# Two rank stages of a low-rank layer run as one, into the two halves of the rank bank

**Profiler page.** One profiled execution on the slowest core, in us unless ns is written; L12 is line 12 of the kernel. 1 busy time (PEld: TensorE's weight loads), 2 busy tenths in 40 slices (PEclk: granted clock), 3 DMA queues, 4 the chain that ended last, 5 costly groups with the idle time before them and its releaser, 6 DMA issues.

```text
span 72.4 us, 1760 instructions
## 1 busy us (share of the span) xinstructions
PE 67.0 (92%) x715; PEld 50.3 (70%) x715; DVE 46.4 (64%) x70; ACT 51.1 (71%) x88; POOL 8.9 (12%) x24
## 2 busy tenths in 40 slices
PE   3999899999999999999999999999999999999900
PEld 1316486778768887778687886888788868878800
DVE  3229771839995589375965399258937596574830
ACT  0758999056997899189937996589928992775520
POOL 3004100840004000400022000400040002200000
PEclk9999999999999999999999999999999999999999
DMA  0999999999999999999999899727060707037494
GB/s 0 227 392 371 377 368 397 421 404 424 413 399 421 409 425 418 413 435 402 336 360 309 347 343 370 286 79 276 34 256 0 285 14 290 0 161 290 186 383 140
DMA packets 7063, 21.47 MB, mean 297 GB/s; under 512 B 784, under 2 KB 2448, under 8 KB 7056
## 3 DMA queue, kind: packets, MB, share of 16 engines
q1 hardware_dynamic: 6768, 21.11, 76.1%
q10 hardware_dynamic: 288, 0.26, 1.0%
HBM read 12.98 MB, written 8.39 MB: 295 GB/s over the span
## 4 chain that ended last, share of the span: by engine, by line
PE 84%; DMA 6%; SPq 2%; ACT 2%; issue 1%; DVE 1%; ACTq 0%
PE py L340 60%; PE py L412 12%; PE pz L395 11%; DMA raw<-packed 6%; SPq L137 2%; ACT py L219 1%; ACT x_hi L206 1%; SPq L145 1%; DVE raw L294 1%; ACT py L226 1%; ACTq L218 0%
## 5 line engine op out<-in xcount | busy, mean ns | idle before, releaser
L294 DVE TENSOR_TENSOR raw<-py,raw 128x512 f32<-128x512 f32 (+1 forms) x33 | 20.8, 669 | 9.1 <-ACT py L226 9.0
L340 PE MATMUL py<-x_hi,w_hi 128*128 128x512 f32 (+1 forms) x64 | 26.2, 410 | 0.4 <-ACT py L219 0.4
L226 ACT ACTIVATE py<-py 128x512 f32<-128x512 f32 (+1 forms) x33 | 17.5, 559 | 10.5 <-PE py L412 8.8
L340 PE MATMUL py<-x_lo,w_hi 128*128 128x512 f32 (+1 forms) x64 | 24.8, 387 | 0.0
L340 PE MATMUL py<-x_hi,w_lo 128*128 128x512 f32 (+1 forms) x64 | 24.5, 383 | 0.0
L275 DVE TENSOR_TENSOR x_lo<-raw,x_hi 128x1024 fp32r<-128x1024 f32 x12 | 14.6, 1220 | 5.5 <-ACT x_hi L211 5.5
L219 ACT COPY py<-bias 128x512 f32<-128x512 f32 (+1 forms) x31 | 16.7, 571 | 1.8 <-DVE raw L294 1.8
L340 PEld LDWEIGHTS py<-x_hi,w_hi 128*128 128x128 f32 x64 | 12.0, 188 | 4.6 <-ACT py L219 1.0
L211 ACT CAST x_hi<-raw 128x1024 fp32r<-128x1024 f32 x12 | 12.5, 1043 | 2.5 <-DMA raw<-packed 2.5
L340 PEld LDWEIGHTS py<-x_hi,w_lo 128*128 128x128 f32 x64 | 12.0, 188 | 2.7 <-issue 0.2
L340 PEld LDWEIGHTS py<-x_lo,w_hi 128*128 128x128 f32 x64 | 12.0, 188 | 2.1
(11 more groups left out here) (18 smaller groups left out, 9.2 us busy)
## 6 DMA issues: line engine op xcount, KB each, us to landing
raw<-packed SPq DMA_DIRECT2D x12, 768.0 KB, 8.4
outT<-raw SPq DMA_DIRECT2D x15, 512.0 KB, 5.1
raw<-packed SPq DMA_DIRECT2D x8, 256.0 KB, 4.5
raw<-packed SPq DMA_DIRECT2D x8, 128.0 KB, 4.8
w_raw<-wT ACTq DMA_DIRECT2D x2, 128.0 KB, 3.9
outT<-raw SPq DMA_DIRECT2D x1, 256.0 KB, 2.4
outT<-raw SPq DMA_DIRECT2D x2, 128.0 KB, 2.4
cond_fc<-bias_in SPq DMA_DIRECT2D x1, 129.0 KB, 4.2
```

The costliest lines, as they stand in the source:

```text
L226: nc.scalar.activation(y_of(u), y_of(u), ACT.Gelu).then_inc(gelu_done, 1)
L294: nc.vector.tensor_tensor(x, y_of(u), x, ALU.add).then_inc(added, 1)
L340: return nc.tensor.matmul(y_of(u), w[:, c, o * P:(o + 1) * P], x[g % XR][:, c * BANK + lo:c * BANK + hi], start=u < LATE_BIAS and (n, c) = ...
```

**Timings so far.**

| | before |
|---|---|
| median time | 74.16 us (74.11 to 74.58) |
| profiled execution's own time | 74.39 us |
| its span | 72.4 us |
| TensorE matmuls busy | 67.0 us, 92% of the span |
| ScalarE busy | 51.1 us, 71% |
| VectorE busy | 46.4 us, 64% |
| chain that ended last, TensorE's share | 84% |
| rank matmuls (L395) on that chain | 11% |

**Computes.**

```python
# x: (128, 64, 256), side: (128, 1, 256, 16), cond: (128, 256), W: (256, 256)
u = v = side
z1 = jnp.einsum('bfi,bir->bfr', x, v[:, 0]) / 256
z = jnp.einsum('bfr,bor->bfo', z1, u[:, 0]) / 16
y = jnp.einsum('bfi,oi->bfo', x, W) + fc_bias + z + cond[:, None, :]
out = x + jax.nn.gelu(y, approximate=False)
```

**Patch.** From the third round on, every second call of `ranks` makes the rank stages of two rounds, k and k+1: first round k's 32 tile matmuls into the first half of the bank `pz`, then round k+1's into the second half. It waits for the loads of all four groups of the two rounds, and for the mask of round k-1, and then raises `z_done` by two after the last matmul. The finish stage of an odd round then follows the main matmuls directly. `mask_z` reads the half that belongs to its round. The first two rounds are as they were.

```diff
--- before.py
+++ after.py
@@ -279,7 +279,7 @@
                 dve.wait_ge(z_done, k + 1)
                 if k >= 2:
                     dve.wait_ge(y_done, 4 * (k - 1))
-                nc.vector.tensor_tensor(z[k % 2][:, 0:2 * PAIR], pz[:, 0:2 * PAIR],
+                nc.vector.tensor_tensor(z[k % 2][:, 0:2 * PAIR], pz[:, k % 2 * 2 * PAIR:(k % 2 + 1) * 2 * PAIR],
                                         mask[:, :, :, :].rearrange("p g b f -> p (g b f)"),
                                         ALU.mult).then_inc(z_ready, 1)
 
@@ -381,21 +381,23 @@
                     last = unit(u)
                 last.then_inc(main_done, 1)
 
-            def ranks(k):
-                for g in (2 * k, 2 * k + 1):
+            def ranks(*rounds):
+                for g in range(2 * rounds[0], 2 * (rounds[-1] + 1)):
                     for piece in (("x0", "x1", "v") if g < EARLY else ("all",)):
                         pe.wait_ge(landed[g][piece], 16)
-                if k >= 1:
-                    pe.wait_ge(z_ready, k)
-                for layer in range(2):
-                    for c in range(C):
-                        for tile in range(TILES):
-                            g, pair = 2 * k + tile % 2, tile // 2 * 2 + layer
-                            at = c * BANK + pair * PAIR
-                            last = nc.tensor.matmul(pz[PR * tile:PR * (tile + 1), layer * PAIR:(layer + 1) * PAIR],
-                                                    v_of(g, c, pair), x_of(g)[:, at:at + PAIR],
-                                                    start=c == 0, stop=c == C - 1)
-                last.then_inc(z_done, 1)
+                if rounds[0] >= 1:
+                    pe.wait_ge(z_ready, rounds[0])
+                for k in rounds:
+                    for layer in range(2):
+                        for c in range(C):
+                            for tile in range(TILES):
+                                g, pair = 2 * k + tile % 2, tile // 2 * 2 + layer
+                                at = c * BANK + pair * PAIR
+                                z_at = (k % 2 * 2 + layer) * PAIR
+                                last = nc.tensor.matmul(pz[PR * tile:PR * (tile + 1), z_at:z_at + PAIR],
+                                                        v_of(g, c, pair), x_of(g)[:, at:at + PAIR],
+                                                        start=c == 0, stop=c == C - 1)
+                last.then_inc(z_done, len(rounds))
 
             def finish(k):
                 for g in (2 * k, 2 * k + 1):
@@ -430,7 +432,8 @@
             unit(5).then_inc(main_done, 1)
             main(3)
             for k in range(2, K):
-                ranks(k)
+                if k % 2 == 0:
+                    ranks(k, k + 1)
                 finish(k - 1).then_inc(y_done, 4)
                 main(2 * k)
                 if k < K - 1:
```

**Estimate beforehand.** The prediction took TensorE to bound the kernel where the change acts. Its terms summed as 74.16 + 1.7 - 0.6 = 75.3 us; it forecast 75.2 us, between 73.9 and 75.9 us.

**Effect.** Run time went up by 1.0%.

The merged kernel takes 75.09 us (median of six runs, 74.88 to 75.47) against 74.31 us for the kernel before on the same chip (six runs, 74.11 to 74.62). The ratio is 1.0101, with a 95% interval from 1.0070 to 1.0132: slower by about 0.8 us.

A forecast was written before the change was run, and what follows sets the result against it.

The forecast's parts named there:

- The forecast wait: Ahead of the third round's merged rank stage, TensorE would stand still some 1.7 us until group 7's load lands near 22.0 us.
- That nothing behind gives the wait back: Behind the third round's rank stage, TensorE's stages stand back to back, so no slack would make up the 1.7 us.
- The forecast saving: At the edges between rank and finish stages, three merged pairs would save 3 x 0.20 = 0.6 us.
- The step argued for: Two rank stages run together would meet the 0.20 us before the finish stage's weight loads once instead of twice.
- No wait at the later pairs: The next pair, near 36 us, needs group 11, landing at 33.1 us: no wait there, nor for group 15.
- The sum: Whole kernel: 74.16 us before, plus 1.7 us of wait, minus 0.6 us saved, gives 75.3 us.
- The way to the other side: At the third round, group 7 lands by 20.4 us in most executions, leaving only the saving: 73.6 us.

**Why the time came out so.**

**Main cause: the first merged stage waits for a load.** In the merged kernel the rank stages (x times v) of two rounds run as one, and the matmuls of the third round stand behind a wait for the load of group 7, which is data of the fourth round and which they don't use. It landed at 21.6 us, TensorE could have begun near 20.3 us, and it stood still for 1.53 us. With that wait alone, and nothing merged, the kernel took 75.60 us instead of 74.39 us; with the merging alone, in the two later pairs of rounds whose data are there, 73.88 us; with all three pairs merged and each round waiting for its own groups, 74.13 us. Cost and gain were thus each seen by themselves.

**The forecast wait** was 1.7 us, from the issue of group 7's load (about 10.5 us) plus 11.5 us to landing, set against the start of the stage at 20.4 us. These figures give 22.0 - 20.4 = 1.6 us, so the term was 0.1 us too large by its own rows. It was 1.5 us in the merged kernel's trace. The reading was sound in kind: in the traces of the two kernels and of the three experiments group 7 landed between 21.4 and 22.0 us, and undisturbed the stage began, or would have begun, between 20.3 and 20.9 us.

**That nothing behind gives the wait back** held. TensorE's stages follow each other without a gap from the third round on, and the wait alone cost 1.2 us of the time for 1.36 us of waiting; from the stage that waits to the last finish stage that kernel took 44.19 us, the kernel before 44.20 us. The Trainium skill states in "TensorE: Matmul & The Clock Gate", section "Step-by-step: what each phase is for", that matmuls stay in program order. The trace agrees: the finish stage of the second round stood behind the waiting rank stage for the whole 1.53 us, though its own operands had been copied by 16.3 us (the copies start at 15.41 us and take 0.85 us).

**The forecast saving** was 0.20 us for each of the three pairs of rounds: the whole gap between the last weight load of a rank stage and the first of the finish stage (rank results times u), met once instead of twice. The size nearly held. From the first weight load of a merged stage to that of the next are 52.75 - 37.29 = 15.46 us; over the same two rounds the kernel before took 51.63 - 35.99 = 15.64 us. A pair thus saves 0.18 us, and the three saved 0.55 us against the 0.6 us of the forecast.

The step argued for gives less. An undisturbed pair of rank stages saves 2 x 1.01 - 1.88 = 0.14 us. Adding 32 matmuls to a stage lengthens it by 1.88 - 1.01 = 0.87 us, not by the 0.81 us that a single stage's weight loads show: the 64 weight loads of a merged stage take 1.69 us, 0.07 us more than twice 0.81 us, and the gap behind them is 0.20 us as before. So some 0.06 us of the gap are not saved. That the last matmuls run in them is a reading that no run tested.

The rest of the 0.18 us stands in no term of the prediction. A main stage behind a finish stage that no rank stage precedes takes 5.66 us instead of 5.71 us, and the last one, half as long, 2.94 us instead of 2.99 us, at every such place in the three kernels with merged stages. Why is open. It was luck that this makes up for most of what the argued step lacks. The main stage behind the first merged stage is short too, with 5.67 us, but there merging isn't the reason: with nothing but the added wait the one at this place takes 5.66 us.

The Trainium skill says in "TensorEngine Tiling (Array Packing)", section "Key Properties", that a change of tiling mode drains TensorE. The trace agrees in kind: where two stages of one tile shape are joined, 0.14 us fall away. That it is a drain and not some other cost of a stage's start was not tested.

**No wait at the later pairs** was forecast and held: the gap ahead of the second pair's stage is 0.35 us in the merged kernel, as before. The loads behind the wait were issued later, group 11's at 27.31 instead of 24.92 us, but it needed only 5.5 us then and landed at 32.8 us, ahead of the stage at 37.29 us.

**The sum** was +1.7 - 0.6 = 1.1 us. The traces have +1.49 - 0.55 = 0.94 us, and the medians 75.09 - 74.31 = 0.78 us. The wait was forecast 0.2 us too large and the saving 0.05 us, which cancelled a little of it. That the forecast of 75.2 us came within 0.1 us of the measured one is luck in part: it started from 74.16 us, and the kernel before took 74.31 us beside the merged one. The way to the other side, that the load might land in time in most executions, did not occur: all six runs of the merged kernel lie above all six of the kernel before.

**What to carry to other kernels.**

Running two stages as one also moves the second stage's demand for data forward to the start of the first. Set that start against the landing of the last load that the merged stage needs, for each place where it happens; here one place of three was too early and outweighed the gain of all three. The waits can stay divided inside the merged stage, or merging can begin one pair later. And a gap between the weight loads of two stages isn't all overhead, here 0.14 of 0.20 us: what a stage costs at its edge shows when a stage of twice the length is compared with two single ones. What a change is worth in all shows over a whole period of the stages, as neighbours can change too.

**What the runs showed that was not expected.**

Loads of equal size, queued one behind the other, don't land evenly. In the trace of the kernel before group 6 took 10.3 us to land and group 7 11.5 us, from issues 0.5 us apart; in the merged kernel's, with the same order of loads, group 6 took 8.7 us and group 7 11.3 us. Group 6 thus landed near 20.3 us in one execution and near 18.6 us in the other, while group 7 differed by 0.4 us. In the other three traces group 6 took 8.6 to 8.8 us and group 7 11.1 to 11.3 us, as in the merged kernel's. In the merged kernel's trace groups 4, 5 and 6 landed 1.9 us apart, and group 7 3.0 us behind group 6. The first store, of 512 KB, was issued at 18.69 us, within this longer step; whether it held the load of group 7 back was not tested.

A view can show a slowdown that isn't there. The chain has 1.08 us for a single rank stage right behind the wait and 1.01 us for an undisturbed one, and 1.95 us and 1.88 us for merged ones. TensorE's timeline of the merged kernel has 1.95 us with the wait and without:

```profile
21.87 1.95 PE L397 MATMUL pz<-raw 128*32 128x128 f32 x64 [1.47 <-DMA raw<-packed]
...
37.29 1.95 PE L397 MATMUL pz<-raw 128*32 128x128 f32 x64
```

The second stage is at 37.36 us in the chain, where the matmul ahead of it ends, 0.07 us behind its own start. So the matmuls of the stage behind the wait took no longer; only its weight loads did, by 0.03 us (1.72 instead of 1.69 us).

Nor did the wait lower the granted clock, as the row of the stretch with the wait shows (stretch, length, busy time of PE, PEld, DVE, ACT and POOL, granted clock, DMA share, GB/s):

```profile
20.35:29.00 8.65, 7.18 (x115) 6.14 (x115) 4.48 (x7) 5.54 (x11) 0.79 (x2) 1.00 1.00 410
```

The clock was 1.00 of full speed, the upper level of 2.4 GHz, through a stretch in which TensorE did nothing for 1.5 us.
